# Splitting the query projection of a fused attention and FFN layer into smaller interleaved units

**Trace summary.** The page is one execution under the profiler, slowest core; times in us unless marked ns, Lnnn a source line. Parts: engine busy times, 40 slices in busy tenths (PEclk is TensorE's granted clock), DMA queues, the critical chain, the costliest instruction groups (busy, mean ns, idle before and its releaser), DMA issues. The chain is left out here.

```text
span 2567.2 us, 26000 instructions; the slowest of 8 cores (2554.3 to 2567.2 us)
## 1 busy us (share of the span) xinstructions
PE 1778.6 (69%) x8992; PEld 732.4 (29%) x9088; DVE 828.6 (32%) x1746; ACT 958.6 (37%) x1125; POOL 87.4 (3%) x135
## 2 busy tenths in 40 slices
PE   1188888899965454532478788788778788786662
PEld 0144444444421111111123233232323223231121
DVE  4433333330003433344342323333232333321133
ACT  3311111110110101122267475666658575667600
POOL 0011010100010000000000000000000000000000
PEclk9999999999985555555589798888879888888887
DMA  2244343311132101011200000000000000010054
GB/s 75 67 52 50 38 50 37 48 15 41 50 93 34 41 21 33 25 41 58 49 5 1 9 1 9 1 5 5 5 5 1 5 1 1 1 32 2 25 197 172
DMA packets 75135, 89.85 MB, mean 35 GB/s; under 512 B 52994, under 2 KB 53122, under 8 KB 74882
## 3 DMA queue, kind: packets, MB, share of 16 engines
q0 software_dynamic: 62768, 45.62, 11.3%
q1 hardware_dynamic: 12242, 42.57, 5.0%
HBM read 100.24 MB, written 16.78 MB: 46 GB/s over the span
## 5 line engine op out<-in xcount | busy, mean ns | idle before, releaser
L903 ACT ACTIVATE BIG<-SC,sBM 128x1024 bf16<-128x1024 f32 x640 | 683.7, 1110 | 318.6 <-PE SC L889 243.4
L936 PE MATMUL AV<-BIG 128*65 128x512 bf16 x1280 | 421.1, 412 | 87.3 <-DVE BIG L917 36.3
L889 PE MATMUL SC<-BIG 64*128 64x512 bf16 x1280 | 261.7, 414 | 1.3 <-PEq L164 1.3
L765 PE MATMUL KV<-BIG 128*128 128x128 bf16 x2048 | 184.7, 247 | 37.7 <-DVE BIG L984 19.8
L488 ACT ACTIVATE sSG<-Gps 128x512 bf16<-128x512 f32 x96 | 57.3, 597 | 378.6 <-PE Gps L474 378.6
L474 PE MATMUL Gps<-RA,wgT 128*128 128x512 bf16 x752 | 195.2, 404 | 1.3 <-issue 0.7
L772 DVE CAST BIG<-KV 128x128 bf16<-128x128 f32 x256 | 75.1, 293 | 364.7 <-PE KV L765 364.1
L484 PE MATMUL Ups<-RA,wuT 128*128 128x512 bf16 x744 | 180.5, 382 | 1.3
L765 PEld LDWEIGHTS KV<-BIG 128*128 128x128 bf16 x2048 | 143.5, 111 | 97.8 <-issue 94.6
L936 PEld LDWEIGHTS AV<-BIG 128*65 128x65 bf16 x1280 | 103.0, 115 | 238.9 <-issue 229.1
L528 PE MATMUL Dps<-BIG 128*128 128x512 bf16 x752 | 165.1, 379 | 2.2 <-PEq L164 1.4
(11 more groups left out here) (79 smaller groups left out, 1288.1 us busy)
## 6 DMA issues: line engine op xcount, KB each, us to landing
xstA<-x_q SPq DMA_DIRECT2D x32, 512.0 KB, 4.2
xstb<-x_kv SPq DMA_DIRECT2D x32, 512.0 KB, 3.5
g_spill<-xstA POOLq DMA_DIRECT2D x16, 512.0 KB, 2.9
gt<-g_spill POOLq DMA_DIRECT2D x16, 512.0 KB, 5.9
out<-ot SPq DMA_DIRECT2D x16, 512.0 KB, 3.0
wgc<-wg POOLq DMA_DIRECT2D x24, 256.0 KB, 3.8
wuc<-wu POOLq DMA_DIRECT2D x24, 256.0 KB, 5.1
wdc<-wd POOLq DMA_DIRECT2D x24, 256.0 KB, 5.9
```

Source lines behind the costliest of these rows:

```text
L765: t.matmul(o, l, r, start=st_, stop=sp),
L889: t.matmul(SC2[bi][:, h * QBS:(h + 1) * QBS], Kp[par][h * 64:(h + 1) * 64, c * 128:(c + 1) * 128], Q_all[h * 64:(h + 1) * 64, p, j * QBS:( ...
L903: s.activation(expb[bi], SC2[bi][:, 0:2 * QBS], AF.Exp, scale=cfg.SM, bias=sBM[par][:, col:col + 1]),
L936: t.matmul(AVps[h][:], Vaug[par][:, c, h, :], expb[bi][:, h * QBS:(h + 1) * QBS], start=st_, stop=sp),
```

**Starting point.**

| what | value |
|---|---|
| time, median of 2 runs | 2617.63 us (2575.8 and 2659.46) |
| time of the profiled execution | 2568.76 us |
| its span on the slowest core (core 2) | 2567.2 us |
| PE, DVE, ACT busy over the span | 69%, 32%, 37% |
| stage of the diff (first to last work of the loop of 32 tiles) | about 770 to 1290 us of the span |
| DVE, PE busy in it, 1010 to 1050 us | 15.94 and 19.44 us of 40 |
| DVE, PE busy in it, 1180 to 1220 us | 18.02 and 12.15 us of 40 |
| granted clock of PE in these two stretches | 0.59 and 0.50 of full speed |

**Computes.**

```python
xn = layernorm(x)                                # x: 4 x 4096 x 1024, f32
q = split_heads(xn @ Wq) + pos                   # 16 heads of 64
k = split_heads(xn @ Wk) + pos
v = split_heads(xn @ Wv)
scores = einsum('bhqd,bhkd->bhqk', q, k) * 1024 ** -0.5
attn = softmax(where(causal, scores, -big))
s = merge_heads(einsum('bhqk,bhkd->bhqd', attn, v)) @ Wo
h = silu(xn @ wg.T) * (xn @ wu.T)                # hidden 3072, int weights / 127
g = silu(h @ wd.T)
out = x + s * g
```

**Change tried.** The unit for a pair of heads becomes five units. The first loads the weights and projects slice 0. Units two to four project slice k and then issue the squaring, the matmul by ones and the maxima of slice k-1. The fifth does the norm of slice 3. They are due at tiles 2p, 2p, 2p+1, 2p+1 and 2p+2 for pair p. The next slice's matmuls now wait for the eviction of the slice before (`tev`), no longer for its maxima. There is still one PSUM buffer for the slice, and the callback still issues at most three units per tile. The list grows from 59 to 91 units.

```diff
-                def emit_qpair(p):
...
-                    for qs in range(NQW):
...
-                        qps_free[qp] = tev
-                        sqi = qs % 2
-                        tsq = P.op("V", ...)
-                        tmm = P.op("T", ...)
-                        for jj in range(qbs_per_qs):
-                            rlast = P.op("V", ... reduce_max ...)
-                        b4st["sqmm_free"] = rlast
-                        qps_free[qp] = rlast
-                    tok_mq[p] = rlast
+                def q_dma(p):
...
+                def q_qs(p, qs):
...
+                    for ec in range(EC):
+                        w = [qd["tw"], tok_xnown, qps_free[0]]
+                        last = P.op("T", ... matmul ...)
+                    wq_free[par] = last
+                    tev = P.op("V", ... Q_all = Qps[0] + sPQ ..., waits=[last, tpq], inc="sV")
+                    qps_free[0] = tev
+                    qd[("tev", qs)] = tev
+
+                def q_sq(p, qs):
+                    tsq = P.op("V", ... square ..., waits=[qd[("tev", qs)], sqst["free"][sqi]])
+                    tmm = P.op("T", ... matmul by ones ..., waits=[tsq, tok_consts, b4st["sqmm_free"]])
+                    rlast = None
+                    for jj in range(qbs_per_qs):
+                        rlast = P.op("V", ... reduce_max ..., waits=[tmm, rlast])
+                    b4st["sqmm_free"] = rlast
+                    if qs == NQW - 1:
+                        tok_mq[p] = rlast
+
+                def qpair_units(p):
+                    units = []
+
+                    def u0(p=p):
+                        q_dma(p)
+                        q_qs(p, 0)
+                    units.append((2 * p, u0))
+                    for k in range(1, NQW):
+                        def uk(p=p, k=k):
+                            q_qs(p, k)
+                            q_sq(p, k - 1)
+                        units.append((2 * p + k // 2, uk))
+                    units.append((2 * p + NQW // 2,
+                                  lambda p=p: q_sq(p, NQW - 1)))
+                    return units
...
-                b34q = [(2 * p_, lambda p_=p_: emit_qpair(p_))
-                        for p_ in range(NP)]
+                b34q = []
+                for p_ in range(NP):
+                    b34q += qpair_units(p_)
```

More of the change, by code:

```diff
@@ L583, in build_program @@
                 qbs_per_qs = max(1, 4 // NQW)
-                def emit_qpair(p):
+                qst = [dict(), dict()]
+                def q_dma(p):
                     par = p % 2
                     dsem = "dS0" if par == 0 else "dS1"
[L588 to L591, removed]
-                    rlast = None
-                    for qs in range(NQW):
[L594 to L613, removed]
-                        qps_free[qp] = tev
-                        sqi = qs % 2
[L616 to L626, removed]
-                        for jj in range(qbs_per_qs):
[L628 to L635, removed]
-                        b4st["sqmm_free"] = rlast
-                        qps_free[qp] = rlast
-                    tok_mq[p] = rlast
@@ new lines, in q_dma @@
+                    qst[par]["tw"] = P.op(
+                        "G", lambda g, o=Wsl[par][:],
+                        s=wqr[:, :, p * 128:(p + 1) * 128]:
+                        g.dma_start(out=o, in_=s),
+                        waits=[wq_free[par], tok_f2T], inc=dsem, amt=16)
+                def q_qs(p, qs):
+                    par = p % 2
+                    qd = qst[par]
+                    last = None
+                    for ec in range(EC):
+                        w = [qd["tw"], tok_xnown, qps_free[0]]
+                        if p == 0 and qs == 0 and ec == 0:
+                            w += [tok_f2S, tok_f1V]
+                        last = P.op(
+                            "T", lambda t, o=Qps[0][:],
+                            l=Wsl[par][:, ec, :],
+                            r=xn_own[:, ec, qs * QW:(qs + 1) * QW],
+                            st=(ec == 0), sp=(ec == EC - 1):
+                            t.matmul(o, l, r, start=st, stop=sp),
+                            waits=w, inc="sT" if ec == EC - 1 else None)
+                    wq_free[par] = last
+                    tev = P.op("V", lambda v,
+                               o=Q_all[:, p, qs * QW:(qs + 1) * QW],
+                               a=Qps[0][:],
+                               b=sPQ[:, qs * QW:(qs + 1) * QW]:
+                               v.tensor_tensor(o, a, b, ALU.add),
+                               waits=[last, tpq], inc="sV")
+                    qps_free[0] = tev
+                    qd[("tev", qs)] = tev
@@ new lines, in q_sq @@
+                def q_sq(p, qs):
+                    par = p % 2
+                    qd = qst[par]
+                    sqi = qs % 2
+                    tsq = P.op("V", lambda v, o=sSQ[sqi][:, 0:QW],
+                               a=Q_all[:, p, qs * QW:(qs + 1) * QW]:
+                               v.tensor_tensor(o, a, a, ALU.mult),
+                               waits=[qd[("tev", qs)], sqst["free"][sqi]],
+                               inc="sV")
+                    tmm = P.op("T", lambda t, o=SQp1[0:1, 0:QW],
+                               l=sONE[:], r=sSQ[sqi][:, 0:QW]:
+                               t.matmul(o, l, r, start=True, stop=True),
+                               waits=[tsq, tok_consts,
+                                      b4st["sqmm_free"]], inc="sT")
+                    sqst["free"][sqi] = tmm
+                    rlast = None
+                    for jj in range(qbs_per_qs):
+                        j = qs * qbs_per_qs + jj
+                        rlast = P.op(
+                            "V", lambda v, p=p, j=j, jj=jj:
+                            v.reduce_max(
+                                sMQ[0:1, p * 4 + j:p * 4 + j + 1],
+                                SQp1[0:1, jj * QBS:(jj + 1) * QBS],
+                                axis=AX.X),
+                            waits=[tmm, rlast], inc="sV")
+                    b4st["sqmm_free"] = rlast
+                    if qs == NQW - 1:
+                        tok_mq[p] = rlast
```

**After the run.** The edit saved 2.6% of the run time.

The changed kernel is 2.6% faster than the kernel before: the ratio is 0.9737, with a 95% interval of 0.9711 to 0.9763. The profiled execution took 2503.95 us, where the kernel before took 2568.76 us. The median of all 11 runs is 2569.22 us (2500.51 to 2598.49), and of the kernel before, over 10 runs, 2593.2 us. In some executions of either kernel the cores of a die ran at a lower granted clock; they are in these medians, and the ratio leaves them out. The gain of 2.6% is twice the 1.3% that was summed up, and "faster by over 2%" had been given a chance of 0.14.

What follows compares the result with a forecast made beforehand. The prediction took waits in one PE and VectorE chain to bound the stage. Savings of 15 us on maxima and 18 us on copies summed to 33 us, 1.3% of 2568.76 us; it forecast 2540 us, range 2508 to 2585 us.

Steps and rivals of the forecast that it cites:

- The stage is one chain of PE and VectorE in program order, and neither engine is full: Query slices: each wait in the chain adds to the time; a slice takes 6.57 us from start to start.
- A slice's next matmuls skip the maximum, but still wait behind the squaring and the matmul by ones, 15 us in all: Query slices: 0.93 us saved in 16 of 24 middle units, 15 us; 1.47 and 0.58 us stay exposed.
- Key and value units that fall behind their tile until about tile 27 stop waiting for the copies of transposed data, 18 us: Key and value units: three units a tile leave a backlog, saving 18 of 23 us of PE's waits for copies.
- the case that it took to be unlikely: Tile boundaries: split units expose every maximum before the next normalization, plus eight fifth units: about 16 us more, 2585 us.
- I expect the granted clock in this stage to stay near half: Changed stage: granted clock stays near half; no time saving from a higher clock was put in the sum.

**Why the prediction was right in its direction and half in its size.**

The changed kernel was forecast 33 us faster, by waits alone. (The sum gives 2536 us; the forecast of 2540 us stands 4 us above it.) The profiled executions differ by 64.8 us and the changed stage, the projections that run between the tiles, by 66.8 us. Two causes make it up, in the changed kernel against the one before, on core 2: PE waits 39.5 us less, and PE does the same matmuls in 26.4 us less, because its granted clock over the stage is 0.61 in place of 0.53. That the waits came out near the 33 us is partly luck: two terms that the sum left out, 13.2 us less and 13.5 us more, nearly cancel.

- **The stage is one chain of PE and VectorE in program order, and neither engine is full: right.** Of 516.6 us PE was busy 218.6 and VectorE 202.9 us. What lies before and behind the stage kept its time to within 3 us. With two matmuls added in the wait for each of 24 maxima, the other matmuls of PE took 31.7 us less, hardly any other wait moved, and the stage shrank by 30.3 us: PE's work was not hidden behind another engine.

- **A slice's next matmuls skip the maximum, but still wait behind the squaring and the matmul by ones, 15 us in all: the right mechanism and about the right size, with one term left out.** PE's 22.4 us of waits for the maxima became 5.2 us of waits for the eviction, 17.2 us less. The wait for the squares also fell, from 49.3 to 36.1 us, which the sum had left as it was. With the whole pair of heads kept as one unit and only its inner order changed, all waits of PE fell by 22.2 us.

- **Key and value units that fall behind their tile until about tile 27 stop waiting for the copies of transposed data, 18 us: the row was right, the gain was not there.** These waits did fall by 18.0 us, and in the trace they are back from tile 27 on. But a tile then often ends on a query or key unit rather than on the short value unit, and VectorE still has work of that unit to do before the next tile's normalization. PE waits 5.38 us for that normalization behind a value unit of the kernel before, 5.88 us behind a query unit that ends on its matmul by ones, and up to 6.2 us behind a key unit; in all the transposes waited 13.5 us more. The prediction had named this wait in the case that it took to be unlikely, and had no term for it in the sum. With the limit of three units a tile lifted, so that nothing falls behind, all waits of PE sum to 268.5 us, with the limit to 267.8 us. So the backlog brought nothing in waits, and the stage without it took 432.4 us in place of 449.8 us, in a single execution.

- **"I expect the granted clock in this stage to stay near half": wrong, and this is the step that failed.** It rose from 0.53 to 0.61, and eight matmuls of a slice took 1.90 us in the stretches at the upper level in place of 3.57 us. In the kernel before, PE worked 3.57 and 0.58 us of the 6.57 us of a slice; four of the eight pairs of heads stayed at the lower level through all of it, and four ran partly at the upper one (0.57 to 0.64), so the clock there was not settled at half to begin with. With the kernel before unchanged but for two more matmuls in the wait for each of 24 maxima, the stage took 486.3 us in place of 516.6 us, at a clock of 0.62: the chain got no shorter there, so the clock alone gives these 30 us. The prediction took every duration from rows at the lower level, and saw a gain only where a wait goes away.

- **What stays open.** Splitting the pair into four units, each with its old inner order, also lifted the clock to 0.62 (stage 476.4 us), and lifting the limit of three brought 0.67. The runs show that order and spreading both move the clock. They do not separate which sequence within a tile does it, nor why equal pairs of the kernel before ran at 0.50 and at 0.64.

**What to carry to other kernels.**

In a stage where TensorE runs at its lower clock level and stalls on a chain, price a reordering twice, with the matmul durations of the rows as they are and with those of a stretch at the upper level: here that second term was 26.4 of 66.8 us. A cheap test is to fill the stalls with matmuls whose results are overwritten. And a wait that a backlog removes has to be looked for at the next in-order engine: here 18.0 us of waits went away and 13.5 us appeared in front of the next normalization.

**What the runs showed of the hardware that was not expected.**

- A kernel got faster by doing more: 48 added matmuls of 512 columns made it 0.9% faster (ratio 0.9913, 0.9897 to 0.9929), because the clock of the stage rose from 0.53 to 0.62 and its other matmuls took 31.7 us less.
- With PE idle of 1.47 and 0.93 us in turn, and 3.57 and 0.58 us of work between, the clock stayed at 0.50 over four whole pairs of heads; the same sequence ran at 0.57 to 0.64 in the other four. With 0.93 us turned into 0.61 us of work and 0.39 us of wait, the matmuls of the query slices took 504 ns on average in place of 607 ns, and in twelve of the 32 slices the eight matmuls ran at the upper level (1.89 us), which none did before.
- The transposes, which follow 5.4 to 6.3 us of idle PE in nearly all tiles, took 32.4 us in the stage in all six kernels, whatever the clock of the rest. The granted clock during them was 0.50 in every tile of core 2: each tile starts at the lower level.
- A VectorE instruction that does not use the result of the one before started 0.61 us after it (917.11 to 917.72 us); one that waits for that result started 0.79 us after it (913.11 to 913.90 us), with the same 0.69 us instruction ahead. The difference of 0.18 us is about the 0.19 us by which the wait for the squares became 1.28 us in place of 1.47 us.
